# VectorE makes the sums and gates of a row, and the layer norm of x moves into tiles 11 to 15

**Profiler page.** How to read it: one execution, slowest core, us unless ns; L and a number is a source line. 1 busy time by engine, 2 the same in 40 slices (tenths; PEclk the granted TensorE clock), 3 DMA queues, 4 the chain that set the end, 5 groups by cost and what they waited for, 6 DMA issues and landing times.

```text
span 1177.0 us, 13705 instructions
## 1 busy us (share of the span) xinstructions
PE 885.3 (75%) x4304; PEld 412.6 (35%) x4304; DVE 752.8 (64%) x1658; ACT 800.7 (68%) x1346; POOL 622.2 (53%) x405
## 2 busy tenths in 40 slices
PE   7778756977598776976779765977769777987655
PEld 3334522432343333432334323433424334432211
DVE  3723176588476876578664884668665786655664
ACT  5334226967497674976579673986749675998796
POOL 5984278357464664467374574546554675512001
PEclk9889677988799887999889897998879988998888
DMA  6846655778567875777747784777747687545563
GB/s 246 267 158 222 252 169 183 264 299 342 203 235 271 317 295 179 274 311 304 276 151 278 306 335 180 252 276 307 297 176 278 265 326 272 197 158 187 204 238 125
DMA packets 49784, 290.63 MB, mean 247 GB/s; under 512 B 5536, under 2 KB 7712, under 8 KB 23072
## 3 DMA queue, kind: packets, MB, share of 16 engines
q1 hardware_dynamic: 49712, 289.76, 66.2%
HBM read 285.54 MB, written 4.19 MB: 246 GB/s over the span
## 4 chain that ended last, share of the span: by engine, by line
PE 27%; ACT 22%; DVE 21%; POOL 13%; issue 13%; DMA 3%; ACTq 0%; DVEq 0%; POOLq 0%
DVE k_rows L465 11%; PE acc L892 8%; PE acc L991 8%; ACT left L684 7%; ACT adjt L763 6%; ACT adjt L771 5%; POOL k_rows L350 4%; POOL deg_inv L361 4%; DVE adjt L542 3%; PE work L870 3%; PE work L970 2%; POOL ln_var L379 2%; POOL std_inv L390 2%; DMA adjt<-adj_t 2%; PE work L919 2%
## 5 line engine op out<-in xcount | busy, mean ns | idle before, releaser
L350 POOL TENSOR_TENSOR k_rows<-pair 128x1024 f32<-128x1024 f32 (+1 forms) x192 | 357.6, 1873 | 53.4 <-DMA pair<-adj_pairs 48.2
L991 PE MATMUL acc<-adjt,weighed 128*64 128x512 f32 x1024 | 288.9, 691 | 93.4 <-ACT weighed L781 93.3
L465 DVE CUSTOM_DVE_ANT_0 k_rows<-k_rows,gate 128x1024 f32<-128x1024 f32 (+1 forms) x192 | 250.4, 1331 | 100.5 <-POOL k_rows L350 93.2
L361 POOL TENSOR_TENSOR deg_inv<-deg,minus_half 128x1 f32<-128x1 f32 x128 | 148.2, 1158 | 268.2 <-DVE deg L479 267.2
L763 ACT ACTIVATE adjt<-adjt,edge 128x2048 f32<-128x2048 f32 x128 | 255.7, 1998 | 12.3 <-DVE low_b L544 12.3
L771 ACT ACTIVATE adjt<-adjt,shift 128x2048 f32<-128x2048 f32 x128 | 255.6, 1997 | 0.2
L892 PE MATMUL acc<-left,scaled 128*64 128x512 f32 (+3 forms) x576 | 171.4, 562 | 61.0 <-ACT scaled L694 60.9
L542 DVE CUSTOM_DVE_ANT_0 adjt<-adjt,src_row 128x1024 f32<-128x1024 f32 x128 | 175.4, 1370 | 63.7 <-ACT exps L753 52.1
L870 PE MATMUL work<-cst,k_rows 128*128 128x128 f32 x960 | 154.8, 297 | 68.9 <-DVE deg_part L465 62.4
L892 PE MATMUL acc<-k_rows,scaled 128*64 128x512 f32 (+3 forms) x640 | 194.8, 607 | 6.6 <-ACT scaled L694 6.6
L870 PEld LDWEIGHTS work<-cst,k_rows 128*128 128x128 f32 x960 | 111.3, 150 | 209.8 <-DVE deg_part L465 119.7
(11 more groups left out here) (71 smaller groups left out, 750.6 us busy)
## 6 DMA issues: line engine op xcount, KB each, us to landing
adjt<-adj_t SPq DMA_DIRECT2D x128, 1024.0 KB, 4.8
pair<-adj_pairs SPq DMA_DIRECT2D x80, 1024.0 KB, 6.9
pair<-adj_pairs SPq DMA_DIRECT2D x16, 896.0 KB, 6.8
pair<-adj_pairs SPq DMA_DIRECT2D x16, 768.0 KB, 6.8
pair<-adj_pairs SPq DMA_DIRECT2D x16, 640.0 KB, 3.9
pair<-adj_pairs SPq DMA_DIRECT2D x16, 512.0 KB, 3.8
pair<-adj_pairs SPq DMA_DIRECT2D x16, 384.0 KB, 3.3
x_norm<-x_rows SPq DMA_DIRECT2D x8, 512.0 KB, 9.0
```

The lines of the kernel that those rows point to most:

```text
L350: nc.gpsimd.tensor_tensor(k_rows[:, at:at + w], p[:, 0:w], p[:, w:2 * w], ALU.add).then_inc(s_sum, 1)
L361: nc.gpsimd.tensor_tensor(deg_inv[:, r:r + 1], deg[:, r:r + 1], minus_half[:, :], ALU.pow).then_inc(s_deg, 1)
L465: nc.vector.tensor_tensor_reduce(k, k, gate[:, GATE_AT[r] + at:GATE_AT[r] + at + w], 0.5, 0.0, ALU.mult, ALU.add, deg_part[:, col:col + 1] ...
L991: m = pe.matmul(chunk_of(acc1, q), weighed[j % 2][:, :], adjt[j % ADJT_SLOTS][:, q * CHUNK:(q + 1) * CHUNK], start=(j == 0), stop=False)
```

**Starting point.**

- median of 3 runs: 1172.05 us (1171.89 to 1179.13)
- the profiled execution, its span: 1178.84 us, 1177.0 us
- TensorE (PE) busy: 885.3 us, 75%
- ScalarE (ACT) busy: 800.7 us, 68%
- VectorE (DVE) busy: 752.8 us, 64%
- GpSimd (POOL) busy: 622.2 us, 53%
- sums on GpSimd, `k_rows<-pair`: 192, 357.6 us, mean 1873 ns
- gates on VectorE, `k_rows<-k_rows,gate`: 192, 250.4 us, mean 1331 ns; 93.2 us idle before them for GpSimd's sums
- DMA: 290.63 MB, mean 247 GB/s, busy 66.2%
- chain that ended last: PE 27%, ACT 22%, DVE 21%, POOL 13%, issue 13%, DMA 3%

**Task.**

```python
A = sigmoid(U @ U.T)                          # one gate matrix for all batches

def layer0(x, W):                             # W = adj
    K = 0.5 * (W + swapaxes(W, -1, -2)) * A
    d = rsqrt(maximum(K.sum(axis=-1), 1e-12))
    K = K * d[:, :, None] * d[:, None, :]
    return w_scale * einsum('bnm,bmc->bnc', K, x)

def layer1(inp, adj):
    h = inp @ W
    lh = leaky_relu(h, 0.2)
    e = (lh @ a[:64, 0])[:, :, None] + (lh @ a[64:, 0])[:, None, :]
    dj = 0.8 * adj + 0.2 * e
    att = softmax(where(dj > 0, dj, -1e12), axis=1)
    return relu(einsum('bij,bjo->bio', att, h))

x = x + layer0(maximum(layernorm(x), 0), adj)
x = x + layer1(maximum(layernorm(x), 0), adj)
```

**Patch.** VectorE now makes a row by itself: `make_row` first adds the two halves of each of the row's units, with the waits that GpSimd's sums had, and then multiplies each unit by its gate. GpSimd makes no sums any more and keeps the inverses, the centring and normalizing, and the sum of lone nodes. The rows of batch b + 2 are made one in each tile from 8 to 15; the loads of SyncE follow the new places. In the layer norm of x for batch b + 3 the mean moves from tile 13 to tile 11, the centring from tile 14 to 12, the squares from tile 15 to 13, the variance from the step's end to tile 14, and normalizing from the step's end to tile 15.

```diff
@@ -99,15 +99,15 @@
 ROWS_AT = {1: [7, 8], 2: [9], 3: [10, 11], 4: [12], 5: [13, 14], 6: [15], 7: [16, 17]}
 NEXT_AT = {10: [1, 2], 11: [3], 12: [4], 13: [5], 15: [6]}
-GATE_NEXT_AT = {8: [0], 9: [1], 10: [2], 11: [3], 12: [4], 14: [5]}
-GATE_NEXT_END = [6, 7]
-SUM_IN = {r: UNITS_OF[r + 1] for r in range(UNIT - 1, TILES - 1)}
-SUMS_NEXT_AT = {7: [0], 8: [1, 2], 9: [3, 4], 10: [5, 6], 11: [7, 8], 12: [9, 10], 13: [11], 14: [12, 13], 15: [14]}
-SUMS_NEXT_END = [15]
-AHEAD = min(min(units) for units in SUM_IN.values())
-
-
-J_RESID, J_CENTER, J_HIDDEN, J_COLUMNS, J_STD, J_EDGE, J_NEXT = 8, 9, 10, 11, 11, 13, 13
+MAKE_NEXT_AT = {8: [0], 9: [1], 10: [2], 11: [3], 12: [4], 13: [5], 14: [6], 15: [7]}
+
+
+def units_of_rows(rows):
+
+    return [n for r in rows for n in UNITS_OF[r]]
+
+
+J_RESID, J_CENTER, J_HIDDEN, J_COLUMNS, J_STD, J_EDGE, J_NEXT = 8, 9, 10, 11, 11, 13, 11
 C_ID, C_W, C_CENTER, C_COL, C_VAR, C_SCALE = 0, P, 2 * P, 3 * P, 3 * P + 4, 3 * P + 6
 C_COLS = C_SCALE + 1
@@ -285,18 +285,16 @@
             def step(b, l0, more):
                 for j in range(1, TILES):
                     if l0:
-                        load_pairs_behind(b + 1, [n for r in ROWS_AT.get(j, []) for n in SUM_IN.get(r, [])], not more)
+                        load_pairs_behind(b + 1, units_of_rows(r for r in ROWS_AT.get(j, []) if UNIT <= r < TILES), not more)
                     if j >= 2:
                         load_adjt_behind(b, j - 2, not l0)
                     if more:
-                        load_pairs_behind(b + 2, SUMS_NEXT_AT.get(j, []), False)
+                        load_pairs_behind(b + 2, units_of_rows(MAKE_NEXT_AT.get(j, [])), False)
                     if j == 4 and l0 and b > 0:
                         load_xt(b + 1)
                     if j == J_RESID and b + 3 < BATCH:
                         load_x(b + 3)
                 load_adjt_behind(b, TILES - 2, not l0)
-                if more:
-                    load_pairs_behind(b + 2, SUMS_NEXT_END, False)
                 if l0:
                     load_adjt_behind(b, TILES - 1, False)
                 sp.wait_ge(s_out, b + 1)
@@ -316,9 +314,9 @@
             for j in range(ADJT_SLOTS):
                 load_adjt(0, j)
             load_xt(1)
-            load_pairs_behind(1, range(len(UNITS_OF[0]), 6), False)
+            load_pairs_behind(1, units_of_rows([1, 2]), False)
             load_x(2)
-            load_pairs_behind(1, range(6, AHEAD), False)
+            load_pairs_behind(1, units_of_rows(range(3, UNIT)), False)
             for b in range(BATCH - 2):
                 step(b, True, True)
             step(BATCH - 2, True, False)
@@ -328,31 +326,6 @@
         @block.gpsimd
         def _(pool):
-            def sum_unit(b, n):
-
-                r, c0, c1 = UNITS[n]
-                first = n == UNITS_OF[r][0]
-                again = b > 0
-                if r >= UNIT:
-
-                    if r == UNIT:
-                        pool.wait_ge(s_filled, turned_by(b, UNIT - 1))
-                    pool.wait_ge(s_mm0, TILES * b + r - UNIT + 1)
-                elif r == 0 and first and again:
-
-                    pool.wait_ge(s_filled, turned_by(b - 1, TILES - 1))
-                    pool.wait_ge(s_mm0, TILES * b - 3)
-                elif r == 5 and first and again:
-                    pool.wait_ge(s_mm0, TILES * b)
-                pool.wait_ge(s_pair[n % PAIR_SLOTS], 16 * (len(UNITS) // PAIR_SLOTS * b + n // PAIR_SLOTS + 1))
-                at, w = K_AT[r] + (c0 - r) * P, (c1 - c0) * P
-                p = pair[n % PAIR_SLOTS]
-                nc.gpsimd.tensor_tensor(k_rows[:, at:at + w], p[:, 0:w], p[:, w:2 * w], ALU.add).then_inc(s_sum, 1)
-
-            def sum_row(b, r):
-                for n in UNITS_OF[r]:
-                    sum_unit(b, n)
-
             def invert_degree(b, r):
                 pool.wait_ge(s_degc, TILES * b + r + 1)
@@ -361,12 +334,10 @@
                 nc.gpsimd.tensor_tensor(deg_inv[:, r:r + 1], deg[:, r:r + 1], minus_half[:, :],
                                         ALU.pow).then_inc(s_deg, 1)
-            def row(b, r, units):
+            def row(b, r):
                 if r >= 2:
                     invert_degree(b, r - 2)
-                for n in units:
-                    sum_unit(b, n)
             def center(n):
                 pool.wait_ge(s_mean, n + 1)
@@ -405,46 +376,32 @@
             def step(b, l0, more):
                 for j in range(1, TILES):
                     for n, r in rows_of(b, j):
-                        row(n, r, SUM_IN.get(r, []))
+                        row(n, r)
                     if l0 and j == J_STD:
                         invert_std(b + 1)
-                    if more:
-                        for n in SUMS_NEXT_AT.get(j, []):
-                            sum_unit(b + 2, n)
                     if j == J_NEXT + 1 and b + 3 < BATCH:
                         center(b + 3)
+                    if j == TILES - 1 and b + 3 < BATCH:
+                        normalize(b + 3)
                 lone(b)
-                if more:
-                    for n in SUMS_NEXT_END:
-                        sum_unit(b + 2, n)
-                if b + 3 < BATCH:
-                    normalize(b + 3)
             nc.gpsimd.memset(minus_half[:, :], -0.5).then_inc(s_const, 1)
             pool.wait_ge(s_const, 2)
             center(0)
-            sum_row(0, 0)
             normalize(0)
-            sum_row(0, 1)
-            sum_row(0, 2)
             for r in range(2, TILES + 2):
-                if r + 1 < UNIT:
-                    sum_row(0, r + 1)
-                row(0, r, UNITS_OF[r + 1] if r + 1 in range(UNIT, TILES) else [])
+                row(0, r)
                 if r == 2:
                     center(1)
                 if r == 5:
                     normalize(1)
-            sum_row(1, 0)
-            sum_row(1, 1)
+            row(1, 2)
             invert_std(0)
-            row(1, 2, UNITS_OF[2])
             for r in range(3, EARLY_ROWS + 1):
-                row(1, r, UNITS_OF[r])
+                row(1, r)
                 if r == 4:
                     center(2)
             normalize(2)
-            sum_row(1, EARLY_ROWS + 1)
             for b in range(BATCH - 2):
                 step(b, True, True)
             step(BATCH - 2, True, False)
@@ -453,19 +410,34 @@
         @block.vector
         def _(dve):
-            def k_unit(b, n):
-
-                r, c0, c1 = UNITS[n]
-                dve.wait_ge(s_sum, len(UNITS) * b + n + 1)
-                if b == 0:
-                    dve.wait_ge(s_drained, GATE_TURNS_BY[r])
-                at, w = (c0 - r) * P, (c1 - c0) * P
-                col = 6 * r + (1 if r >= UNIT or c0 > r else 0)
-                k = k_rows[:, K_AT[r] + at:K_AT[r] + at + w]
-                nc.vector.tensor_tensor_reduce(k, k,
-                                               gate[:, GATE_AT[r] + at:GATE_AT[r] + at + w],
-                                               0.5, 0.0, ALU.mult, ALU.add,
-                                               deg_part[:, col:col + 1]).then_inc(s_k, 1)
+            def make_row(b, r):
+
+                for n in UNITS_OF[r]:
+                    _, c0, c1 = UNITS[n]
+                    if r == UNIT:
+                        dve.wait_ge(s_filled, turned_by(b, UNIT - 1))
+                    if r >= UNIT:
+                        dve.wait_ge(s_mm0, TILES * b + r - UNIT + 1)
+                    elif n == 0 and b > 0:
+                        dve.wait_ge(s_filled, turned_by(b - 1, TILES - 1))
+                        dve.wait_ge(s_mm0, TILES * b - 3)
+                    elif r == 5 and c0 == r and b > 0:
+                        dve.wait_ge(s_mm0, TILES * b)
+                    dve.wait_ge(s_pair[n % PAIR_SLOTS], 16 * (len(UNITS) // PAIR_SLOTS * b + n // PAIR_SLOTS + 1))
+                    at, w = K_AT[r] + (c0 - r) * P, (c1 - c0) * P
+                    p = pair[n % PAIR_SLOTS]
+                    nc.vector.tensor_tensor(k_rows[:, at:at + w], p[:, 0:w], p[:, w:2 * w], ALU.add).then_inc(s_sum, 1)
+                for n in UNITS_OF[r]:
+                    _, c0, c1 = UNITS[n]
+                    dve.wait_ge(s_sum, len(UNITS) * b + n + 1)
+                    if b == 0:
+                        dve.wait_ge(s_drained, GATE_TURNS_BY[r])
+                    at, w = (c0 - r) * P, (c1 - c0) * P
+                    col = 6 * r + (1 if r >= UNIT or c0 > r else 0)
+                    k = k_rows[:, K_AT[r] + at:K_AT[r] + at + w]
+                    nc.vector.tensor_tensor_reduce(k, k, gate[:, GATE_AT[r] + at:GATE_AT[r] + at + w],
+                                                   0.5, 0.0, ALU.mult, ALU.add,
+                                                   deg_part[:, col:col + 1]).then_inc(s_k, 1)
             def degree(b, r):
@@ -477,10 +449,6 @@
                                         ALU.add).then_inc(s_degp, 1)
                 dve.wait_ge(s_degp, TILES * b + r + 1)
```

(39 more changed lines are left out.)

**Estimate beforehand.** The prediction took VectorE to set the pace in tiles 8 to 15 and one VectorE-GpSimd chain to hold up each batch's end; 43 - 6 - 9 + 5 = 33 us gained gave 1139 us, between 1112 and 1166.

**Outcome.** The kernel now needs 4.0% less time.

The changed kernel took 1126.45 us (median of 4 runs, 1125.61 to 1128.5), the kernel before 1172.36 us (median of 4): a ratio of 0.9596, with a 95% interval of 0.9565 to 0.9628. That is 46 us less. The profiled execution of the kernel before was 6.5 us above that median, so the two traces differ by more than the medians: 1177.0 against 1124.7 us, or 52.3 us.

A forecast was written before the change was run, and what follows sets the result against it.

The forecast's parts named there:

- this step: End of layer 1's batches: taking the chain out saves some 8 us in each of five, about 3 us in the sixth, 43 us.
- the forecast's 1.5 us: Batch's end: a degree on VectorE, its inverse on GpSimd and the scaling stay there, about 1.5 us.
- The forecast's second step: Tiles 8 to 15: a row's sums and gates on VectorE cost 4.6 us, where sum-delayed gates took 4.2 us.
- VectorE's extra work in tiles 8 to 15: Rows 0 to 6 up to tile 15's logits: 50.6 us against 49.7 us, about 1 us for each of six batches, 6 us.
- waits on pair tiles: VectorE's waits for pair tiles: 1.5 us a batch allowed, 9 us.
- The strongest way to the other side: VectorE waits some 2 us in each of seven tiles of six batches, 84 us, ending at 1214 us; slower by over 1%: 0.09.
- The 418 GB/s: Loads in the first tiles: about 3 MB per 7.5 us, near 418 GB/s, the most a stretch moved.
- the start: Start, GpSimd busy 43.7 of 50 us: rows come sooner, but batch 1's rows cost VectorE twice; 5 us gained.
- the likeliest case: Whole kernel: 1139 us predicted, 33 us gained; faster by over 1% with 0.82.
- the range: Whole kernel: between 1112 and 1166 us.

**Why the prediction was right, and where a term was mis-sized.**

**The main cause.** Two VectorE instructions mark each batch: the residual, layer 0's addition to x in tile 8 of a step, and the output, the last addition of layer 1 at the step's end. In the first six steps the stretch from a batch's output to the next residual became 43.9 us shorter in all, out of 52.3 us between the two traces, because nothing stands there any more between the hidden rows of the next batch and the first degree. Before, VectorE gated rows 6 and 7 (2.9 us) and reduced the squares (1.4 us), GpSimd raised the variance to its power and multiplied x (2.9 and 1.9 us), and only then came the degree's inverse that ScalarE and TensorE waited for. With the norm put back at the end, and the sums left on VectorE, the ratio to the kernel before was 0.9964 instead of 0.9596 and this stretch 7.6 us longer in each of five batches; with only rows 6 and 7, sums and gates, put back there the ratio was 0.9766 and the stretch 6.0 us longer. The forecast was that some 8 us go in each of five batches and 3 us in the sixth, 43 us. Measured were 8.1 us in each of five and 3.4 us in the sixth: this step held. What stays of the chain came out longer than the forecast's 1.5 us, 1.9 us up to the scaling, as the inverse takes 1.56 us there and not 0.55 us.

**What the engine of the sums has to do with it.** The forecast's second step was that VectorE can take the sums over almost for nothing, as its gates are slowed by GpSimd's sums; it held. Moving the norm out of the end paid with either engine: done alone, with all sums on GpSimd, it gave 0.9824. Moving the gates of rows 6 and 7 out as well did not pay with the sums on GpSimd: with all the places of the change the end was nearly as short (57.4 instead of 56.9 us), but tiles 8 to 15 were 3.6 us a batch longer than before, and the ratio was 0.9838. There a gate of 1024 columns beside a GpSimd sum took 3.0 us instead of 1.2 us, and 14 gates with their waits cost VectorE 29.2 us; making the 14 sums as well, alone, cost it 29.8 us. With the sums on VectorE too, tiles 8 to 15 were 1.8 us longer than before, and the ratio 0.9596. So of the 52.3 us between the traces the places alone give 19.9 us, and the sums' engine, with one reordering that came with it, 32.4 us: 19.0 us of them up to the second residual and 10.9 us in tiles 8 to 15. The sums and rows moved without the norm gave only 0.9964; norm and sums together gave more than the two gains added. The Trainium skill's page "SBUF — State Buffer", section "Who interferes with whom", says that a VectorE instruction with two SBUF inputs and a GpSimd instruction that reads SBUF contend, and that the port pair they share is an exclusive lock. The trace agrees: the gate takes 1.22 us alone and 3.09 us when a GpSimd sum has begun 0.7 us before it, and it ends 1.1 us after that sum.

**What the tiles gave back.** The forecast took 6 us for VectorE's extra work in tiles 8 to 15 and 9 us for waits on pair tiles (the buffers that hold the two halves of a unit), 15 us in six steps. Measured were 11.0 us. The parts came out otherwise. In the step that was compared row by row, rows 0 to 6 took 52.3 instead of 49.7 us up to the logits of tile 15, 1.6 us of that a wait for a pair tile and 1.0 us extra work, as forecast; from there to the output it was then 1.4 us shorter (18.0 instead of 19.4 us), which was not forecast and whose cause is open. Over six steps the waits were 15.4 us, 2.6 us a batch and not 1.5. They sat before the second pair tile of row 3 in tile 11, 1.6 to 3.0 us a batch, with the DMA engines 93% busy around it. Whether a fourth buffer would remove them was not tried. The strongest way to the other side, a wait of 2 us in each of seven tiles, did not come: it was one tile of the seven, and two more only in one batch. The 418 GB/s that the forecast called the most a stretch moved was only the most of the stretches looked at: from 117 to 122 us of the same trace it was 429 GB/s. The last two batches, which the forecast left out, took 2.3 us more; the cause is open.

**The term that was mis-sized: the start.** The forecast gave the start 5 us, since rows would come sooner but batch 1's rows would cost VectorE twice. Up to the second residual it was 13.3 + 8.5 = 21.8 us. The first 13.3 us are batch 0's: with its sums alone back on GpSimd the first residual came at 111.0 instead of 97.7 us. There each degree's inverse stood on GpSimd behind two sums of a later row, 2.8 to 3.6 us. The cost for batch 1 did not reach the path: behind its gates VectorE had sat idle for 17.3 us, waiting for the column sums of batch 0, and it still waits there for 8.7 us. And one reordering in the diff was overlooked: GpSimd now makes the degree inverse of batch 1's row 0 before a power of 2.9 us that waits for a variance, so TensorE multiplies meanwhile; with that order undone the stretch between the two residuals grew by 4.8 us. Of the remaining 3.7 us, 2.75 us are eight matmuls on the path that ran at a granted clock of 0.58 to 0.63 before and 1.00 after. Why is open, and these 3.7 us are hardly more than what that stretch differs between executions: two kernels with the instructions of the kernel before up to there took 124.6 and 124.5 us where its own trace has 127.4 us.

**The sum.** 43 - 6 - 9 + 5 = 33 us were forecast. In the traces it is 43.9 - 11.0 - 2.3 + 21.8 = 52.4 us (52.3 by the spans), and 46 us by the medians, as the profiled execution of the kernel before was 6.5 us above its median. The kernel came out 12.6 us below the likeliest case and inside the range. The start alone gave 16.8 us more than forecast; it is the term of this sum that was clearly off.

**What to carry to other kernels.**

Look for the stretch in which the busiest engines wait for one short chain, here 9.7 us for TensorE and ScalarE at each batch's end, and ask of each link whether it is needed there: the norm of a batch that is three ahead was not. Work taken out of such a chain must land where the receiving engine has room, and two engines that slow each other on the same tiles are poor company: GpSimd's 192 sums, 357.6 us of its time, saved VectorE next to nothing (VectorE's busy time with its waits for those sums was 846 us before, and with its waits for pair tiles 836 us after). In a diff with large moves, read the small reorderings in each engine's queue too; the order of two lines was worth 4.8 us here.

**What the runs showed of the hardware.**

VectorE and GpSimd hold each other up in both directions. In the kernel before, this sum of GpSimd holds up a gate of 1024 columns that VectorE begins at 378.13 us: the gate takes 3.09 us and ends at 381.22 us, 1.1 us after the sum, where an undisturbed one takes 1.22 us.

```profile
377.45 2.69 POOL L350 TENSOR_TENSOR k_rows<-pair 128x896 f32<-128x896 f32 x1 [1.96 <-DMA pair<-adj_pairs]
```

In the other direction, GpSimd's inverse of one degree (128 x 1) takes 0.54 us, and 1.55 us when VectorE has begun a two-operand instruction just before it. Timelines of the kernel after, GpSimd and then VectorE:

```profile
421.25 1.55 POOL L334 TENSOR_TENSOR deg_inv<-deg,minus_half 128x1 f32<-128x1 f32 x1 [7.59 <-DVE deg L451]
423.89 0.54 POOL L334 TENSOR_TENSOR deg_inv<-deg,minus_half 128x1 f32<-128x1 f32 x1 [1.08 <-DVE deg L451]
```

```profile
421.18 1.23 DVE L510 CUSTOM_DVE_ANT_0 adjt<-adjt,src_row 128x1024 f32<-128x1024 f32 x1
422.33 1.22 DVE L512 CUSTOM_DVE_ANT_0 adjt<-adjt,exps 128x1024 f32<-128x1024 f32 x1
```

The first inverse starts 0.07 us after the logits that read `adjt` and `src_row`, both in SBUF, and ends 0.4 us after them; the second stands free. The slowed inverse, 1.56 us long, is on the chain at the end of all six steps. VectorE's next instruction reads `exps`, which is in PSUM, and nothing in these rows is slowed by it. Whether the order of the two halves of the logits could give this 1.0 us back was not tried.
